# A graph network's first edge stage: the bias as a row of the basis, tanh from PSUM, weighted one-hots on ScalarE, low codes by scalar comparisons

## The chip, the core and the metric

The kernel runs on one core of a Trainium2 chip. The core has TensorE (matmuls, results in PSUM), VectorE, ScalarE, GpSimd and SyncE, and 16 DMA engines. Each engine works through its own queue of instructions, and semaphores order the engines among each other. The metric is the device time of one execution in microseconds.

## What is computed

The kernel computes four graph layers one after the other on 3125 nodes with 128 features and 53125 edges that are sorted by destination. The change lies in the first layer alone. With the edge distances d, sources src and destinations dst that is:

```python
rbf = exp(-(d[:, None] - centers) ** 2 / (2 * width * width))      # 50 centers
cut = 0.5 * (cos(pi * d / 10) + 1) * (d <= 10)
W = (silu(rbf @ fw1 + fb1) @ fw2 + fb2) * cut[:, None]
messages = (h[src] @ pw + pb) * W
agg = segment_sum(messages, dst)
```

The later layers need, for each node, the sum of the features of its neighbours (twice, with different features) and the sum of the edge features that arrive at it, and then four gated layers over all edges.

## The kernel before

The edges are padded to 104 groups of 512, and a group is four tiles of 128 edges. The function `edges_filter_and_counts` is one pass over the groups, and every engine has its own order of work, written out by hand. It does two things at once: it sums the first layer's messages and the edge features by destination, and it builds a table `counts` of how often each source meets each destination, from which later layers' neighbour sums are made by matmuls.

GpSimd runs only `gather_straight`: for each group four indirect DMAs that fetch the rows of the node table for the tile's 128 sources. `rows` has four buffers, and the gathers of group g wait until the multiplication of group g-4 is done:

```python
for g in range(G):
    u = g % U
    wait(pool, s_free, g - U + 1)
    for q in range(T):
        pool.indirect_dma_start(out=rows[:, u, q, :], ...).then_inc(s_rows[u], 16)
```

SyncE loads the distances (copied to 50 partitions) and the edge features. ScalarE makes the basis in two activations (Square, Exp) and, for silu(z) = (z/2)(1 + tanh(z/2)), first the half `half` = z/2 with the halved bias out of PSUM (`halves`, L1750), then `tanh` (L1757) of it. It also moves each of the four count tiles of a group from PSUM into the byte table (`kept`, L1764). TensorE does the first matmul (`up`, L1800), the second (`down`, L1808), the counts (`count`, a product of two one-hots and a carry for a destination that began in the tile before, L1815 and L1818) and the sums by destination (`sums`: edge features times one-hot, L1828, messages times weighted one-hot, L1832).

VectorE does the rest, in this order for a step j: the one-hot of places of group j+1 (`hot`, L1868); the codes of group j+1 (`coded`: four comparisons of the 350 keys with a scalar per partition, L1884, the carry, L1885, and the low codes of all four tiles in one comparison of two broadcast tensors, L1887); the silu product of group j+2 (`hidden`, L1861); the weighted one-hot of group j+1 (`weigh`, one-hot times cutoff, L1875); the bias of the second matmul for group j (L1907), the multiplication by the gathered rows (L1910), and the addition of the sums of group j-2 to the totals (`add`, L1897). The buffers of hidden layer, filter and PSUM are two deep, those of one-hots, codes and rows four deep.

Of the kernel before, what the change touches and what calls it, by code (L numbers as in the profile page):

```python
# [20 lines left out]
ACT = mybir.ActivationFunctionType  # L21
AX_X = mybir.AxisListType.X

P = 128
N = 3125
W = 64
# [9 lines left out]
T = 4  # L36
# [5 lines left out]
R = G // U  # L42
FIRST_SEM = 128
RBF = 50
CUTOFF = 10.0
WIDTH = CUTOFF / RBF * 0.5
LAYERS = 4
# [101 lines left out]
def col(k, i):  # L149
    return k.cols[:, i:i + 1]  # L150
# [1529 lines left out]
def edges_filter_and_counts(nc, k):  # L1680

    with Tensors(nc, k, "e0") as t:
# [1 line left out]
        attr = t.sb("attr", [P, U, T, P])  # L1684
        dist = t.sb("dist", [RBF, 2, GE])
        rbf = t.sb("rbf", [P, 2, GE])
        half = t.sb("half", [P, 2, GE])
        hid = t.sb("hid", [P, 2, GE])
        filt = t.sb("filt", [P, 2, T, P])
        onehot = t.sb("onehot", [P, U, T, W])  # L1690
# [7 lines left out]
        ps_count = [t.ps(f"count{i}") for i in range(2)]  # L1698
        s_clear = t.sem("cleared")
        s_rows, s_dist, s_attr = k.gathered, t.sems("dist", 2), t.sems("attr", U)  # L1700
        s_sq, s_rbf, s_up, s_half, s_tanh, s_hid, s_down, s_biased, s_msg = (
            t.sem(n) for n in ("sq", "rbf", "up", "half", "tanh", "hid", "down", "biased", "msg"))
        s_hot, s_weighted, s_code, s_tile, s_kept, s_sum, s_acc = (
            t.sem(n) for n in ("hot", "weighted", "code", "tile", "kept", "sum", "acc"))
        behind = 2
# [23 lines left out]
        @block.scalar  # L1729
        def _(act):  # L1730
            def squared(j):
                if not j.exists:
                    return
                act.wait_ge(s_dist[j.two], 16 * (j.round * (U // 2) + j.slot // 2 + 1))
                wait(act, s_up, j.g - 1)
                act.activation(rbf[0:RBF, j.two, :], dist[:, j.two, :], ACT.Square, bias=k.minus_centre[0:RBF, :]).then_inc(s_sq, 1)

            def basis(j):
                if not j.exists:
                    return  # L1740
                act.wait_ge(s_sq, j.g + 1)
                act.activation(rbf[0:RBF, j.two, :], rbf[0:RBF, j.two, :], ACT.Exp, scale=-1.0 / (2.0 * WIDTH * WIDTH)).then_inc(s_rbf, 1)

            def halves(j):

                if not j.exists:
                    return
                act.wait_ge(s_up, j.g + 1)
                wait(act, s_hid, j.g - 1)
                act.activation(half[:, j.two, :], ps_hid[j.two][:], ACT.Identity, bias=col(k, COLS["half_fb1"]), scale=0.5).then_inc(s_half, 1)  # L1750

            def tanh(j):
                if not j.exists:
                    return
                act.wait_ge(s_half, j.g + 1)
                wait(act, s_down, j.g - 1)
                act.activation(hid[:, j.two, :], half[:, j.two, :], ACT.Tanh).then_inc(s_tanh, 1)  # L1757

            def kept(j, q):

                at = act.value_load(k.tile_at[0:1, bass.ds(j.g * T + q, 1)], min_val=0, max_val=(NP - 1) * NT)
                act.wait_ge(s_tile, j.g * T + q + 1)
                wait(act, s_kept, j.g * T + q)
                act.activation(k.counts[:, bass.ds(at, KEYS)], ps_count[q % 2][:, 0:KEYS], ACT.Copy).then_inc(s_kept, 1)  # L1764

            act.wait_ge(s_clear, 2)
            squared(At(0, 0))
            basis(At(0, 0))
            squared(At(0, 1))
            basis(At(0, 1))  # L1770
            halves(At(0, 0))
            tanh(At(0, 0))
            squared(At(0, 2))
            basis(At(0, 2))
            halves(At(0, 1))
            tanh(At(0, 1))
            squared(At(0, 3))
            basis(At(0, 3))

            def step(r, u):  # L1780
                j = At(r, u)
                halves(At(r, u, 2))
                kept(j, 0)
                tanh(At(r, u, 2))
                kept(j, 1)
                squared(At(r, u, 4))
                kept(j, 2)
                basis(At(r, u, 4))
                kept(j, 3)

            groups(act, step)

        @block.tensor
        def _(pe):
            def up(j):
                if not j.exists:
                    return
                pe.wait_ge(s_rbf, j.g + 1)
                wait(pe, s_half, j.g - 1)
                pe.matmul(ps_hid[j.two][:], k.fw1[:], rbf[:, j.two, :], start=True, stop=True).then_inc(s_up, 1)  # L1800

            def down(j):
                if not j.exists:
                    return
                pe.wait_ge(s_hid, j.g + 1)
                wait(pe, s_biased, j.g - 1)
                for q in range(T):
                    last = pe.matmul(ps_filt[j.two][:, q * P:(q + 1) * P], hid[:, j.two, q * P:(q + 1) * P], mat(k, MATS["fw2"]), start=True, stop=True)  # L1808
                last.then_inc(s_down, 1)

            def count(j, q, begins):

                pe.wait_ge(s_code, j.g + 1)
                wait(pe, s_kept, j.g * T + q - 1)
                last = pe.matmul(ps_count[q % 2][:, 0:KEYS], low[:, j.slot, q, :], key[:, j.two, q, :], start=True, stop=begins)  # L1815
                if not begins:
                    before, p = (j.slot, q - 1) if q else ((j.slot - 1) % U, T - 1)
                    last = pe.matmul(ps_count[q % 2][:, 0:NT], low[:, before, p, :], carry[:, before, p, :], start=False, stop=True)  # L1818
                last.then_inc(s_tile, 1)

            def sums(j):
                if not j.exists:
                    return
                pe.wait_ge(s_attr[j.slot], 16 * (j.round + 1))
                pe.wait_ge(s_hot, j.g + 1)
                wait(pe, s_acc, j.g - 1)
                for q in range(T):
                    pe.matmul(ps_sum[j.two][:, 0:W], attr[:, j.slot, q, :], onehot[:, j.slot, q, :], start=q == 0, stop=q == T - 1)  # L1828
                pe.wait_ge(s_weighted, j.g + 1)
                pe.wait_ge(s_msg, j.g + 1)  # L1830
                for q in range(T):
                    last = pe.matmul(ps_sum[j.two][:, W:2 * W], filt[:, j.two, q, :], weighted[:, j.slot, q, :], start=q == 0, stop=q == T - 1)  # L1832
                last.then_inc(s_sum, 1)

            warm(pe, k, ps_filt[0])
            up(At(0, 0))
            up(At(0, 1))
            down(At(0, 0))
            up(At(0, 2))
            down(At(0, 1))  # L1840

            def step(r, u):
                j = At(r, u)
                up(At(r, u, 3))
                count(j, 0, isinstance(r, int) and r == 0 and u == 0)
                count(j, 1, False)
                sums(At(r, u, -1))
                count(j, 2, False)
                count(j, 3, False)
                down(At(r, u, 2))  # L1850

            groups(pe, step)
            sums(At(R - 1, U - 1))

        @block.vector
        def _(dve):
            def hidden(j):
                if not j.exists:
                    return
                dve.wait_ge(s_tanh, j.g + 1)  # L1860
                dve.scalar_tensor_tensor(out=hid[:, j.two, :], in0=hid[:, j.two, :], scalar=1.0, in1=half[:, j.two, :],  # L1861
                                         op0=ALU.add, op1=ALU.mult).then_inc(s_hid, 1)

            def hot(j):
                if not j.exists:
# [1 line left out]
                wait(dve, s_sum, j.g - U + 1)  # L1867
                dve.tensor_tensor(onehot[:, j.slot], k.place[:, :, bass.ds(j.g, 1)].broadcast_to([P, T, W]),  # L1868
                                  k.iota[:].unsqueeze(1).broadcast_to([P, T, W]), ALU.is_equal).then_inc(s_hot, 1)

            def weigh(j):
                if not j.exists:
                    return
                dve.wait_ge(s_hot, j.g + 1)
                dve.tensor_tensor(weighted[:, j.slot], onehot[:, j.slot], k.cut[:, bass.ds(j.g * T, T)].unsqueeze(2).broadcast_to([P, T, W]),  # L1875
                                  ALU.mult).then_inc(s_weighted, 1)

            def coded(j):

# [3 lines left out]
                for q in range(T):  # L1883
                    dve.tensor_scalar(key[:, j.two, q, :], k.codes[:], k.key[:, bass.ds(j.g * T + q, 1)], None, ALU.is_equal)  # L1884
                dve.tensor_tensor(carry[:, j.slot], k.carry[:, bass.ds(j.g * T, T)].unsqueeze(2).broadcast_to([P, T, NT]),  # L1885
                                  k.codes[:, 0:NT].unsqueeze(1).broadcast_to([P, T, NT]), ALU.is_equal)
                dve.tensor_tensor(low[:, j.slot], k.low[:, bass.ds(j.g * T, T)].unsqueeze(2).broadcast_to([P, T, P]),  # L1887
                                  k.codes[:, 0:P].unsqueeze(1).broadcast_to([P, T, P]), ALU.is_equal).then_inc(s_code, 1)

            def add(j):  # L1890
                if not j.exists:
# [7 lines left out]
            def step(r, u):  # L1899
# [1 line left out]
                hot(At(r, u, 1))  # L1901
                coded(At(r, u, 1))
                hidden(At(r, u, 2))
                weigh(At(r, u, 1))
                dve.wait_ge(s_down, j.g + 1)
                wait(dve, s_sum, j.g - 1)
                dve.tensor_tensor(filt[:, j.two], ps_filt[j.two][:].rearrange("p (q f) -> p q f", q=T), wide(k, "fb2"), ALU.add).then_inc(s_biased, 1)  # L1907
# [3 lines left out]
                add(At(r, u, -behind))  # L1911

            dve.memset(rbf[:], 0.0).then_inc(s_clear, 1)
            dve.memset(k.counts[:, N * NT:COUNTED], 0).then_inc(s_clear, 1)
            hot(At(0, 0))
            coded(At(0, 0))
            weigh(At(0, 0))
            hidden(At(0, 0))
            hidden(At(0, 1))
            groups(dve, step)  # L1920
# [1227 lines left out]
```

## Time and profile before

| | |
|---|---|
| Median of 3 runs | 3401.32 us (3388.7 to 3402.68) |
| The profiled execution: its time, its span | 3392.65 us, 3390.5 us |
| Busy in the span: TensorE matmul, weight load | 2907.5 us (86%), 2424.6 us (72%) |
| VectorE, GpSimd, ScalarE | 2297.8 us (68%), 2216.4 us (65%), 1621.1 us (48%) |
| Granted TensorE clock, mean | 0.943 |
| The edge stage of the change | from about 57 to 617 us |

The span is the time from the first to the last instruction of one profiled execution. A busy share counts an engine's instructions that work on data. An instruction's idle time is that just before it on its engine, and the view names what ended it; "issue" is idle time in which the engine waited for nothing that the profile shows. PE is TensorE, DVE is VectorE, ACT is ScalarE, POOL is GpSimd. L12 is line 12 of the kernel; a mean in the last column group is in ns.

### The profile page before, as it was taken

The numbers are of one execution on the slowest core, as the hardware profiler recorded it, in microseconds if no ns is written. First come the engines' busy times: TensorE is split into PE (matmuls) and PEld (weight loads), VectorE is DVE, ScalarE is ACT, GpSimd is POOL, SyncE is SP. The second block draws the span as 40 slices with busy tenths as digits, with TensorE's granted clock in tenths as the row PEclk, the third lists the DMA queues.
The fourth block names the chain that finished last, engine by engine and source line by source line (L and its number), as shares of the span: only waits on it lengthen the run. The fifth ranks groups of instructions, "written<-read, shape, count | busy, mean of one in ns | idle before, by whom it ended". The sixth has DMA issues, their size and how long they took to land. (4 is left out here: it accounts for less than half of the span.)

```text
span 3390.5 us, 76065 instructions
## 1 busy us (share of the span) xinstructions
PE 2907.5 (86%) x19027; PEld 2424.6 (72%) x19027; DVE 2297.8 (68%) x5290; ACT 1621.1 (48%) x2830; POOL 2216.4 (65%) x2173
## 2 busy tenths in 40 slices
PE   5888888699997988887799999988888887888885
PEld 3677666444455877877588888768878876888775
DVE  6999988663334555655677777767777776676676
ACT  4777777586653222222344444434333334444443
POOL 5777777232223777776477777467777756777775
PEclk9999999799997999999899999999999988888987
DMA  3444443000004767766699999788888868888884
GB/s 122 125 119 123 122 117 113 13 1 0 10 19 138 219 210 216 214 213 188 215 325 323 324 323 324 244 268 267 260 261 260 258 188 281 266 261 261 260 269 145
DMA packets 432233, 666.69 MB, mean 197 GB/s; under 512 B 70790, under 2 KB 206152, under 8 KB 431897
## 3 DMA queue, kind: packets, MB, share of 16 engines
q1 hardware_dynamic: 338970, 420.29, 37.1%
q0 software_dynamic: 93184, 245.50, 24.9%
q8 instruction: 31, 0.51, 0.1%
q14 instruction: 48, 0.39, 0.0%
HBM read 533.99 MB, written 131.53 MB: 196 GB/s over the span
## 5 line engine op out<-in xcount | busy, mean ns | idle before, releaser
L889 POOL DMA_INDIRECT g_in_rows<-t,g_in_idx x1664 | 1654.8, 994 | 669.8 <-issue 449.4
L2700 ACT ACTIVATE g_in_sig<-g_in_new 128x512 f32<-128x512 f32 x416 | 262.5, 631 | 1179.4 <-DVE g_in_new L2873 1168.6
L2744 PE MATMUL g_in_new<-g_in_dst_rows,g_in_onehot_t 128*128 128x256 f32 x1664 | 542.8, 409 | 85.0 <-ACT g_in_onehot_t L2687 78.0
L1505 POOL DMA_INDIRECT e_in_rows<-t,all_src x416 | 425.4, 1023 | 128.0 <-issue 125.6
L2873 DVE TENSOR_TENSOR g_in_new<-g_in_new,g_in_rows 128x512 f32<-128x512 f32 x416 | 286.1, 688 | 289.3 <-DMA g_in_rows<-t,g_in_idx 254.6
L963 PE MATMUL g_in_sum<-g_in_onehot,g_in_sig 128*128 128x64 f32 x3328 | 453.6, 281 | 0.0
L963 PE MATMUL g_in_sum<-g_in_onehot,g_in_gated 128*128 128x64 f32 x3328 | 431.0, 274 | 14.0 <-DVE gated_in_acc L990 14.0
L2747 PEld LDWEIGHTS g_in_new<-all_mats,g_in_e 128*128 128x128 f32 x2496 | 402.4, 203 | 38.7
L963 PEld LDWEIGHTS g_in_sum<-g_in_onehot,g_in_gated 128*128 128x128 f32 x3328 | 418.8, 197 | 14.8 <-DVE g_in_gated L2877 14.4
L963 PEld LDWEIGHTS g_in_sum<-g_in_onehot,g_in_sig 128*128 128x128 f32 x3328 | 418.8, 197 | 0.0
L2747 PE MATMUL g_in_new<-all_mats,g_in_e 128*128 128x128 f32 x2496 | 403.0, 287 | 0.0
L2744 PEld LDWEIGHTS g_in_new<-g_in_dst_rows,g_in_onehot_t 128*128 128x128 f32 x1664 | 273.0, 201 | 143.2 <-issue 87.1
L2877 DVE TENSOR_TENSOR g_in_gated<-g_in_sig,g_in_rows 128x512 f32<-128x512 f32 x416 | 295.0, 709 | 97.3 <-ACT g_in_sig L2700 83.9
L2678 ACT ACTIVATE g_in_relu<-g_in_new_in,layers_in_shift_edge,layers_in_scale_edge 128x512 f32<-128x512 f32 x416 | 324.0, 802 | 59.8 <-DMA g_in_dst_rows<-t_dst 59.0
L2771 PE MATMUL g_in_t<-all_ident,g_in_new 128*128 128x128 f32 x1248 | 197.9, 282 | 143.5 <-DVE g_in_new L2873 143.0
L944 DVE TENSOR_TENSOR g_in_onehot<-all_place,all_iota 128x256 f32<-128x256 f32 x416 | 173.6, 418 | 199.4 <-PE g_in_sum L963 193.4
L2036 POOL CAST e_in_moving<-counts_in_counts 128x1024 f32<-128x1024 uint8 (+1 forms) x49 | 88.9, 1815 | 286.8 <-PE e_in_sum L2050 238.9
L2771 PEld LDWEIGHTS g_in_t<-all_ident,g_in_new 128*128 128x128 f32 x1248 | 140.2, 142 | 173.0 <-DVE g_in_new L2873 137.2
L1764 ACT ACTIVATE counts_in_counts<-e_in_count 128x350 f32 x416 | 193.2, 464 | 132.2 <-PE e_in_count L1818 128.2
L2024 ACT ACTIVATE e_in_moving<-counts_in_counts 128x1024 f32<-128x1024 uint8 (+3 forms) x119 | 203.6, 1735 | 57.6 <-PE e_in_sum L2050 56.0
L2706 ACT ACTIVATE g_in_new_t<-g_in_t 128x512 f32<-128x512 f32 x312 | 184.3, 591 | 79.8 <-PE g_in_t L2771 69.3
L2848 DVE BATCH_NORM_STATS2 g_in_stat<-g_in_new_t 128x6 f32<-128x512 f32 x312 | 213.5, 684 | 0.0
(248 smaller groups left out, 4755.3 us busy)
## 6 DMA issues: line engine op xcount, KB each, us to landing
g_in_new_in<-new SPq DMA_DIRECT2D x416, 256.0 KB
new<-g_in_new_t SPq DMA_DIRECT2D x312, 256.0 KB
g_in_e_in<-in_attr_t SPq DMA_DIRECT2D x208, 256.0 KB
g_in_e_in<-e SPq DMA_DIRECT2D x208, 256.0 KB
e_in_attr<-in_attr SPq DMA_DIRECT2D x104, 256.0 KB
g_in_rows<-t,g_in_idx POOLq DMA_INDIRECT x1664
g_in_dst_rows<-t_dst SPq DMA_DIRECT2D x832, 32.0 KB
e<-g_in_e SPq DMA_DIRECT2D x104, 256.0 KB
```

The lines of the kernel that those rows point to most:

```text
L889: pool.indirect_dma_start(out=rows[:, u, q, :], out_offset=None, in_=table, in_offset=bass.IndirectOffsetOnAxis(ap=idx[:, u * T + q:u * T ...
L963: last = pe.matmul(ps[:, a * W:(a + 1) * W], tile, self.onehot[:, slot, q, :], start=n == 0, stop=n == len(tiles) - 1)
L1505: pool.indirect_dma_start(out=rows[:, u, q, :], out_offset=None, in_=table, in_offset=bass.IndirectOffsetOnAxis(ap=k.src[:, g * T + q:g * ...
L2024: act.activation(self.moving[:, n % self.SLOTS, 0:of, 0:size(c)], part, ACT.Copy).then_inc(self.s_by_scalar, 1)
L2678: last = act.activation(out[:, j.two, :], values[:, j.slot, :], ACT.Relu, bias=k.shift_edge[:, l:l + 1], scale=k.scale_edge[:, l:l + 1])
L2700: act.activation(sig[:, j.two], new[:, j.two], ACT.Sigmoid).then_inc(s_sig, 1)
L2744: pe.matmul(ps_new[j.two][:, 2 * n * P:2 * (n + 1) * P], onehot_t[:, j.two, n * P:(n + 1) * P], dst_rows[:, j.slot, :], start=True, stop=F ...
L2747: last = pe.matmul(ps_new[j.two][:, q * P:(q + 1) * P], e[:, j.slot, q * P:(q + 1) * P], wC, start=False, stop=q == 2 * n + 1)
L2771: last = pe.transpose(ps_t[j.two][:, q * P:(q + 1) * P], new[:, j.two, q, :], k.ident[:])
L2848: dve.bn_stats(stat4[:, j.slot, :], new_t[:, j.slot, 0:ELAST if j.last else GE]).then_inc(s_bn, 1)
L2873: dve.tensor_tensor(new[:, j.two], edge_terms, rows[:, u, :, 0:P], ALU.add).then_inc(s_new, 1)
L2877: dve.tensor_tensor(gated[:, j.two], sig[:, j.two], rows[:, u, :, P:2 * P], ALU.mult).then_inc(s_gated, 1)
```

## The change

The first layer's bias becomes a row of the first matmul. Row 64 of the weight `fw1` holds the bias, row 64 of the basis is set to one, and a copy `half_fw1` of the weight, halved once at the start of the stage, is what TensorE uses. The PSUM tile of the first matmul so holds z/2 itself. `halves` and its buffer go; `tanh` and the silu product read that PSUM tile, and TensorE's next first matmul into the tile waits for the product in place of the half. The weighted one-hots move from VectorE (one product of 128x256 for a group) to ScalarE (four copies of 128x64 with a scale per partition), at the end of ScalarE's step. The low codes are made by four comparisons of 128x128 with a scalar per partition where one comparison of two broadcast tensors of 128x512 made them. At the start VectorE sets the row of ones and halves the weight, and ScalarE waits for both.

```diff
+BIAS_ROW = 64
...
-        half = t.sb("half", [P, 2, GE])
+        half_fw1 = t.sb("half_fw1", [P, P])
...
-            def halves(j):
-
-                if not j.exists:
-                    return
-                act.wait_ge(s_up, j.g + 1)
-                wait(act, s_hid, j.g - 1)
-                act.activation(half[:, j.two, :], ps_hid[j.two][:], ACT.Identity, bias=col(k, COLS["half_fb1"]), scale=0.5).then_inc(s_half, 1)
-
             def tanh(j):
                 if not j.exists:
                     return
-                act.wait_ge(s_half, j.g + 1)
+                act.wait_ge(s_up, j.g + 1)
                 wait(act, s_down, j.g - 1)
-                act.activation(hid[:, j.two, :], half[:, j.two, :], ACT.Tanh).then_inc(s_tanh, 1)
+                act.activation(hid[:, j.two, :], ps_hid[j.two][:], ACT.Tanh).then_inc(s_tanh, 1)
+
+            def weigh(j):
+                if not j.exists:
+                    return
+                act.wait_ge(s_hot, j.g + 1)
+                for q in range(T):
+                    last = act.activation(weighted[:, j.slot, q, :], onehot[:, j.slot, q, :], ACT.Copy, scale=k.cut[:, bass.ds(j.g * T + q, 1)])
+                last.then_inc(s_weighted, 1)
...
-            act.wait_ge(s_clear, 2)
+            act.wait_ge(s_clear, 4)
...
             def step(r, u):
                 j = At(r, u)
-                halves(At(r, u, 2))
                 kept(j, 0)
                 tanh(At(r, u, 2))
                 kept(j, 1)
...
                 kept(j, 3)
+                weigh(At(r, u, 1))
...
-                wait(pe, s_half, j.g - 1)
-                pe.matmul(ps_hid[j.two][:], k.fw1[:], rbf[:, j.two, :], start=True, stop=True).then_inc(s_up, 1)
+                wait(pe, s_hid, j.g - 1)
+                pe.matmul(ps_hid[j.two][:], half_fw1[:], rbf[:, j.two, :], start=True, stop=True).then_inc(s_up, 1)
...
-                dve.scalar_tensor_tensor(out=hid[:, j.two, :], in0=hid[:, j.two, :], scalar=1.0, in1=half[:, j.two, :],
+                dve.scalar_tensor_tensor(out=hid[:, j.two, :], in0=hid[:, j.two, :], scalar=1.0, in1=ps_hid[j.two][:],
                                          op0=ALU.add, op1=ALU.mult).then_inc(s_hid, 1)
...
-            def weigh(j):
-                if not j.exists:
-                    return
-                dve.wait_ge(s_hot, j.g + 1)
-                dve.tensor_tensor(weighted[:, j.slot], onehot[:, j.slot], k.cut[:, bass.ds(j.g * T, T)].unsqueeze(2).broadcast_to([P, T, W]),
-                                  ALU.mult).then_inc(s_weighted, 1)
...
-                dve.tensor_tensor(low[:, j.slot], k.low[:, bass.ds(j.g * T, T)].unsqueeze(2).broadcast_to([P, T, P]),
-                                  k.codes[:, 0:P].unsqueeze(1).broadcast_to([P, T, P]), ALU.is_equal).then_inc(s_code, 1)
+                for q in range(T):
+                    last = dve.tensor_scalar(low[:, j.slot, q, :], k.codes[:, 0:P], k.low[:, bass.ds(j.g * T + q, 1)], None, ALU.is_equal)
+                last.then_inc(s_code, 1)
...
-                weigh(At(r, u, 1))
...
             dve.memset(rbf[:], 0.0).then_inc(s_clear, 1)
+            dve.wait_ge(s_clear, 1)
+            dve.memset(rbf[BIAS_ROW:BIAS_ROW + 1], 1.0).then_inc(s_clear, 1)
+            dve.tensor_scalar(half_fw1[:], k.fw1[:], 0.5, None, ALU.mult).then_inc(s_clear, 1)
             dve.memset(k.counts[:, N * NT:COUNTED], 0).then_inc(s_clear, 1)
...
-        "fw1": np.concatenate([a["L0_gnn_fw1"], np.zeros((P - RBF, P), np.float32)]),
+        "fw1": np.concatenate([a["L0_gnn_fw1"], np.zeros((BIAS_ROW - RBF, P), np.float32), a["L0_gnn_fb1"].reshape(1, P),
+                               np.zeros((P - BIAS_ROW - 1, P), np.float32)]),
```

Left out of the diff: the semaphore `s_half`, and the lines ahead of the loops that call `halves` and `weigh` for the first groups in the same way.

## Rows read from the trace of the kernel before

**Rows 1.** Windows: length, busy us by engine (instructions), granted clock, DMA share, GB/s.

```profile
core 0: us, PE busy (x) PEld busy (x) DVE busy (x) ACT busy (x) POOL busy (x), PEclk, DMA share, GB/s
75.00:175.00 100.00, 88.30 (x668) 70.25 (x668) 90.18 (x236) 77.31 (x157) 76.44 (x78) 1.00 0.41 120
...
450.00:550.00 100.00, 83.81 (x623) 66.43 (x623) 83.34 (x219) 72.79 (x147) 77.90 (x73) 0.98 0.40 114
```

**Rows 2.** One line's view, the gathers: ns min/median/max, first and last start; waits.

```profile
L1505 POOL DMA_INDIRECT e_in_rows<-t,all_src x416: 940/945/2074, 56.6 to 607.6; - x139
...
  issue: 125.6, 408
  DVE e_in_filt L1910: 2.4, 8
...
  DVE e_in_filt L1910: 17.4, 14
```

**Rows 3.** Timeline of GpSimd at the start: start us, us, instruction, idle before.

```profile
61.10 0.94 POOL L1505 DMA_INDIRECT e_in_rows<-t,all_src  x1 [0.30 <-issue]
...
78.51 0.94 POOL L1505 DMA_INDIRECT e_in_rows<-t,all_src  x1 [0.30 <-issue]
```

**Rows 4.** Timeline of VectorE: first, 70th and last multiplication by the rows.

```profile
75.37 0.69 DVE L1910 TENSOR_TENSOR e_in_filt<-e_in_filt,e_in_rows 128x512 f32<-128x512 f32 x1
...
426.47 0.69 DVE L1910 TENSOR_TENSOR e_in_filt<-e_in_filt,e_in_rows 128x512 f32<-128x512 f32 x1
...
611.20 0.69 DVE L1910 TENSOR_TENSOR e_in_filt<-e_in_filt,e_in_rows 128x512 f32<-128x512 f32 x1 [4.25 <-DMA e_in_rows<-t,all_src]
```

**Rows 5.** Groups of the stage on ScalarE: busy us, mean ns, idle before.

```profile
L1764 ACT ACTIVATE counts_in_counts<-e_in_count 128x350 f32 x416 | 193.2, 464 | 132.2 <-PE e_in_count L1818 128.2 <-ACT counts_in_counts L1764 1.4 <-PE e_in_count L1815 1.2
...
L1750 ACT ACTIVATE e_in_half<-e_in_hid,all_cols 128x512 f32<-128x512 f32 x104 | 71.0, 683 | 4.3 <-PE e_in_hid L1800 3.2
L1757 ACT ACTIVATE e_in_hid<-e_in_half 128x512 f32<-128x512 f32 x104 | 64.7, 622 | 0.1
```

**Rows 6.** Groups on ScalarE over the span: two narrow shapes of other stages.

```profile
L2715 ACT ACTIVATE g_in_node_ah<-all_x_rows,g_in_shift_node,g_in_scale_node 128x64 f32<-128x64 f32 x4 | 1.7, 424 | 0.0
...
L1944 ACT ACTIVATE n_in_tanh<-n_in_half 128x64 f32<-128x64 f32 x1 | 0.3, 256 | 0.0
```

**Rows 7.** Timeline of one group in the middle of the stage, VectorE and ScalarE.

```profile
336.67 0.97 DVE L1884 TENSOR_SCALAR e_in_key_onehot<-all_codes,all_key 128x350 bf16<-128x350 f16 x4
...
337.17 0.46 ACT L1764 ACTIVATE counts_in_counts<-e_in_count 128x350 f32 x1 [0.77 <-PE e_in_count L1818]
...
337.56 0.25 DVE L1885 TENSOR_TENSOR e_in_carry_onehot<-all_carry,all_codes 128x100 bf16<-128x100 f16 x1
337.73 0.68 DVE L1887 TENSOR_TENSOR e_in_low_onehot<-all_low,all_codes 128x512 bf16<-128x512 f16 x1
...
338.33 0.68 DVE L1861 SCALAR_TENSOR_TENSOR e_in_hid<-e_in_hid,e_in_half 128x512 f32<-128x512 f32 x1
...
338.93 0.41 DVE L1875 TENSOR_TENSOR e_in_weighted<-e_in_onehot,all_cut 128x256 f32<-128x256 f32 x1
...
339.26 0.68 DVE L1907 TENSOR_TENSOR e_in_filt<-e_in_filt,all_wide_rows 128x512 f32<-128x512 f32 x1
```

**Rows 8.** Timeline of GpSimd in the middle of the stage.

```profile
297.38 2.07 POOL L1505 DMA_INDIRECT e_in_rows<-t,all_src  x1 [0.30 <-issue]
...
336.81 0.97 POOL L1505 DMA_INDIRECT e_in_rows<-t,all_src  x1 [0.30 <-issue]
338.09 2.07 POOL L1505 DMA_INDIRECT e_in_rows<-t,all_src  x1 [0.30 <-issue]
```

**Rows 9.** Timeline at the start: first memset, first exponential, first matmul.

```profile
56.14 0.91 DVE L1913 MEMSET e_in_rbf<- 128x1024 f32 x1 [5.45 <-PEq L136]
...
60.63 0.63 ACT L1742 ACTIVATE e_in_rbf<-e_in_rbf 50x512 f32<-50x512 f32 x1
...
64.71 1.88 PE L1800 MATMUL e_in_hid<-e_in_rbf,all_fw 128*128 128x512 f32 x4
```

More of the change, by code:

```diff
@@ L1700, in edges_filter_and_counts @@
         s_rows, s_dist, s_attr = k.gathered, t.sems("dist", 2), t.sems("attr", U)
-        s_sq, s_rbf, s_up, s_half, s_tanh, s_hid, s_down, s_biased, s_msg = (
-            t.sem(n) for n in ("sq", "rbf", "up", "half", "tanh", "hid", "down", "biased", "msg"))
+        s_sq, s_rbf, s_up, s_tanh, s_hid, s_down, s_biased, s_msg = (
+            t.sem(n) for n in ("sq", "rbf", "up", "tanh", "hid", "down", "biased", "msg"))
         s_hot, s_weighted, s_code, s_tile, s_kept, s_sum, s_acc = (
@@ L1742, in basis, with tanh @@
                 act.activation(rbf[0:RBF, j.two, :], rbf[0:RBF, j.two, :], ACT.Exp, scale=-1.0 / (2.0 * WIDTH * WIDTH)).then_inc(s_rbf, 1)
-            def halves(j):
+            def tanh(j):
                 if not j.exists:
@@ L1748, in halves @@
                 act.wait_ge(s_up, j.g + 1)
-                wait(act, s_hid, j.g - 1)
-                act.activation(half[:, j.two, :], ps_hid[j.two][:], ACT.Identity, bias=col(k, COLS["half_fb1"]), scale=0.5).then_inc(s_half, 1)
-            def tanh(j):
+                wait(act, s_down, j.g - 1)
+                act.activation(hid[:, j.two, :], ps_hid[j.two][:], ACT.Tanh).then_inc(s_tanh, 1)
+            def weigh(j):
                 if not j.exists:
                     return
-                act.wait_ge(s_half, j.g + 1)
-                wait(act, s_down, j.g - 1)
-                act.activation(hid[:, j.two, :], half[:, j.two, :], ACT.Tanh).then_inc(s_tanh, 1)
+                act.wait_ge(s_hot, j.g + 1)
+                for q in range(T):
+                    last = act.activation(weighted[:, j.slot, q, :], onehot[:, j.slot, q, :], ACT.Copy, scale=k.cut[:, bass.ds(j.g * T + q, 1)])
+                last.then_inc(s_weighted, 1)
             def kept(j, q):
@@ L1770, in _ @@
             basis(At(0, 1))
-            halves(At(0, 0))
             tanh(At(0, 0))
@@ L1774, in _ @@
             basis(At(0, 2))
-            halves(At(0, 1))
             tanh(At(0, 1))
@@ L1778, in _ @@
             basis(At(0, 3))
+            weigh(At(0, 0))
             def step(r, u):
                 j = At(r, u)
-                halves(At(r, u, 2))
                 kept(j, 0)
@@ L1916, in _ @@
             coded(At(0, 0))
-            weigh(At(0, 0))
             hidden(At(0, 0))
```

## The prediction

> **What bounds the kernel now.** The change touches one stage, the first pass over the edges: from about 57 us to 617 us of a span of 3390.5 us. I read that stage from outside in: first its busy shares, then the engine that is never released by another, then the engine that the change relieves.
>
> The busy shares mislead here. VectorE is busy 90 us of 100 early in the stage, TensorE 88, ScalarE 77, GpSimd only 76 [rows 1]. By that table VectorE is the bound and whatever is taken from it is gained. The view of the gather line says otherwise. GpSimd issues 416 indirect gathers (four for each of 104 groups), the first at 56.6 us, the last at 607.6 us. Its 125.6 us of idle time are put down to "issue", 408 times, so 0.31 us before each gather, and not to anybody else. The 2.4 us in eight pieces that are put down to VectorE are the same 0.3 us each [rows 2]. So GpSimd runs without a stop for (607.6 - 56.6) / 415 = 1.328 us a gather, 5.31 us a group.
>
> VectorE would be faster than that. Its multiplications by the gathered rows (L1910) lie at 75.37 and, 69 groups on, at 426.47 us: 5.09 us a group [rows 4]. It starts late: the first group's last gather ended at 61.10 + 0.94 = 62.04 us [rows 3], 13.3 us before the multiplication used it. That lead melts by 5.31 - 5.09 = 0.22 us a group. After some 60 groups it is near what a gather needs to land, and from then on VectorE waits for the rows: 17.4 us in 14 waits [rows 2], the last of them, 4.25 us, ahead of the last multiplication, at 611.20 us [rows 4]. The busy table shows the same: VectorE falls from 90 to 83 us in 100 late in the stage while GpSimd goes from 76 to 78 [rows 1].
>
> Can VectorE ever hold GpSimd back? A gather into a buffer waits for the multiplication four groups earlier. The first gather of the fifth group starts at 78.51 us [rows 3]; the multiplication that frees its buffer ends at 75.37 + 0.69 = 76.06 us [rows 4]. The room is 2.45 us at its smallest, at the start, and grows as the lead melts. So the end of the stage is: start of the gathers, plus 416 times 1.328 us, plus the last landing and what hangs on it. The change touches none of the gathers' instructions.
>
> **The change part by part, per group.**
>
> *VectorE, weights.* The product of one-hot and cutoff (L1875, 0.41 us) goes; the next instruction started 0.33 us behind it [rows 7]: -0.33 us.
>
> *VectorE, low codes.* One 128x512 comparison (L1887), 0.60 us from start to start [rows 7], becomes four of 128x128 against a per-partition scalar. No row has this shape. The nearest is L1884, the same operation with 350 elements: four in 0.89 us (336.67 to 337.56), 0.22 each [rows 7]. With fewer elements the new ones cost at most that, 0.89 in all; at least in proportion to the elements, 0.22 x 128 / 350 = 0.08, 0.33 in all. Against 0.60 that is -0.27 to +0.29; with a fixed part in every instruction the middle is likeliest, 0. That these comparisons do not get cheaper at all is well possible.
>
> *VectorE, silu product.* It reads PSUM in place of SBUF for one operand. L1861 takes 0.68 us now, and L1907, as wide and with an operand in PSUM, 0.68 us too [rows 7]: 0.
>
> VectorE's work is 90.18 / 100 x 5.09 = 4.59 us a group now [rows 1, 4], afterwards 4.0 to 4.6, all under 5.31.
>
> *ScalarE.* The half of the hidden layer (L1750, 683 ns) goes. The tanh (L1757, 622 ns from SBUF) reads PSUM: at most as long as L1750, which reads PSUM with a bias, so 0 to +0.06 us [rows 5]. New are four copies of 128x64 with a scale per partition. Narrow activations elsewhere took 256 ns without such an operand and 424 ns with two [rows 6]: 1.02 to 1.70 us for four, I take 1.36. ScalarE's work is 77.31 / 100 x 5.09 = 3.94 us a group [rows 1, 4]; afterwards 3.94 - 0.68 + 0.03 + 1.36 = 4.65, between 4.3 and 5.0. That is cover from GpSimd's 5.31; beyond it each 0.1 us would cost 104 x 0.1 = 10 us. Queued behind the copies is the next group's first move of counts (L1764), for whose buffer TensorE waits. The gap that this move now spends waiting for TensorE, 0.77 us [rows 7], lies right behind L1750, so there is 0.68 + 0.77 = 1.45 us for 1.36.
>
> *Waits.* TensorE's first matmul of group g+2 now waits until the product of group g has read PSUM, where it waited for the half. That product already releases the second matmuls of group g, which stand ahead of it in TensorE's queue, so it adds nothing. The loop hidden product, bias, second matmul, first matmul, count, counts moved, tanh, product loses the 0.33 us of the weights and gains at most 0.06.
>
> *Start.* VectorE gets a second memset, of one partition but as many columns as the one that takes 0.91 us [rows 9], and a small scaling, and ScalarE now waits for both: about 1.2 us. But the basis that TensorE's first matmul reads was made at 60.63 + 0.63 = 61.26 us, and that matmul began at 64.71 us [rows 9]: 3.4 us of room, and the halving behind the matmul is gone: 0.
>
> *End.* The last gather, its landing, the multiplication at 611.20 us and the sums behind it are as before: 0, at most 1 us either way.
>
> *Gathers.* What remains is whether VectorE's new instructions make a gather longer. A gather over the four comparisons of L1884 (336.81 us) took 0.97 against 0.94 us [rows 2, 8]: +0.03 for 0.89 us of such comparisons. The new four are about 0.6 us: +0.02 us a group, 2 us in 104. The lower end is 0. The upper end: all that the gathers take beyond the shortest pace, 1.328 - (0.94 + 0.31) = 0.08 us x 416 = 33 us, is caused by L1884, and the new ones do it once more: +33 us. I take +2, because the long gathers of 2.07 us come at 297.38 and 338.09 us [rows 8], at one spacing of 40.7 us, eight groups of VectorE's work, which shows no instruction that comes once in eight; and at 338.09 us VectorE had left the comparisons of L1884 0.4 us before [rows 7].
>
> Sum: 3392.65 us (the profiled execution's own time, 2.15 more than its span) + 2 = 3394.7 us. The median of the three runs shown, 3401.32 us, lies 8.7 us above that execution, and the lowest run 4 below. I forecast 3398 us, about midway between the sum and the sum over the median.
>
> **The rivals.**
>
> *The new comparisons hold up the gathers (slower).* Place: GpSimd's 416 gathers. Price: up to +33 us, 3426 us; it decides against me from 0.16 us a group on. For it: the two engines run together all through the stage, and the gather at 336.81 us was longer. Against: by 0.03 us, and half of all gathers take 945 ns or less while the shortest takes 940 [rows 2], though a group's comparisons run for 0.89 of 5.09 us. Chance 7 in 100. The Trainium skill ("SBUF — State Buffer", section "Who interferes with whom") speaks for this rival: VectorE's comparison with a scalar can enter a mode in which it holds the port pair that GpSimd shares, and then the other side blocks fully until the instruction ends. By that rule each new instruction could hold a gather for its whole length, four times 0.15 us in 104 groups, an estimate of 62 us from that page and the lengths above, 3455 us. The trace bears it out only weakly: the same kind of instruction is there 416 times already, for 0.22 us each, 92 us in all, and all gathers together have 33 us to spare for every cause.
>
> *VectorE is the bound after all (faster).* Then 0.33 us x 104 = 34 us are gained, 3358 us. For it: 90% busy. Against: no gather waits for it. Chance 3 in 100. Of the same size: the removed two-tensor instructions were what lengthened the gathers, up to 33 us back, 3360 us; 3 in 100.
>
> *ScalarE becomes the bound (slower).* If a narrow copy takes as long as the 128x350 one, 464 ns [rows 5], four make 1.86 us and the group 5.2 us of work, with TensorE's waits above 5.31: some +10 us, 3405 us. Chance 5 in 100, most of it within the bound of no change.
>
> **How the numbers follow.** Mine 82 in 100. Half a per cent, 17 us, is about what a measurement of this kernel tells from no change: the runs shown spread over 14 us. My own case alone is 3388 to 3404 us. The range takes in ScalarE's rival and the smaller half of the first one: 3384 to 3416 us. Faster by over 0.5%: the two gains, 0.06. Slower by over 0.5%: two thirds of the first rival and a little of ScalarE's and of chance, 0.08. Same 0.86.
>
> **What would show it.** Right: the gather line starts at 56.6 us and its last at 607 to 610 us, with idle time by "issue" alone; VectorE's wait for the rows grows, since its free pace of 4.76 us a group eats the lead of 13.3 us in 24 groups and then waits 0.55 us in each of 80, about 44 us where it was 17.4; the four new comparisons take 0.33 to 0.89 us, the four copies 1.0 to 1.7. Wrong: gathers whose median leaves 945 ns, or a last gather after 615 us (the first rival), gathers that wait for VectorE or a ScalarE that leaves no gap (ScalarE's), or a last gather before 600 us (the gains).

## The result, and the profile after

The changed kernel takes 3380.34 us (median of 5, 3376.34 to 3385.86) where the kernel before, beside it, takes 3400.85 us: a ratio of 0.9944, interval 0.9927 to 0.9961. It is faster by 0.56%, some 19 us. No change was forecast as the likeliest case, 3398 us, and the result lies just outside the range of 3384 to 3416 us.

The windows of the kernel after, as in [rows 1]:

```profile
core 0: us, PE busy (x) PEld busy (x) DVE busy (x) ACT busy (x) POOL busy (x), PEclk, DMA share, GB/s
75.00:175.00 100.00, 94.98 (x709) 75.26 (x708) 89.80 (x289) 88.65 (x227) 76.53 (x78) 0.99 0.43 125
...
450.00:550.00 100.00, 88.68 (x675) 70.58 (x674) 85.30 (x278) 85.42 (x219) 76.17 (x79) 1.00 0.42 124
```

ScalarE is busy 89 us in 100 early on where it was 77. VectorE is not idler by this table, because the same window now holds more groups (4.81 us a group from the second multiplication to the 31st, worked out from their starts). GpSimd's share has hardly moved (early 76.5 where it was 76.4, late 76.2 where it was 77.9), and again it is the wrong row to stop at: a gather that is held up counts as busy. The view of the gather line shows what moved, beside [rows 2]:

```profile
L1506 POOL DMA_INDIRECT e_in_rows<-t,all_src x416: 940/944/1459, 56.8 to 589.1; - x139
...
  issue: 127.4, 414
  DVE e_in_filt L1903: 0.6, 2
...
  DVE e_in_filt L1903: 30.3, 47
```

The first gather starts at 56.8 us (56.6 before), the last at 589.1 us where it was 607.6: (589.1 - 56.8) / 415 = 1.283 us a gather, not 1.328. The shortest and the median gather are what they were, 940 and 944 ns, and the idle time ahead of each is too. Gone are the long ones: the longest is 1459 ns, not 2074. Summed over the 416 gathers, what they take above 944 ns was 32.7 us and is 14.1 us: 18.6 us less. The end of the stage, in the timeline of VectorE (the last multiplication and the last addition), follows it:

```profile
592.64 0.69 DVE L1903 TENSOR_TENSOR e_in_filt<-e_in_filt,e_in_rows 128x512 f32<-128x512 f32 x1 [4.23 <-DMA e_in_rows<-t,all_src]
...
597.67 0.29 DVE L1891 TENSOR_TENSOR all_x_and_h<-all_x_and_h,e_in_sum 128x128 f32 x1 [3.10 <-PE e_in_sum L1832]
```

The last addition of the kernel before, in the same view:

```profile
616.24 0.29 DVE L1897 TENSOR_TENSOR all_x_and_h<-all_x_and_h,e_in_sum 128x128 f32 x1 [3.10 <-PE e_in_sum L1832]
```

After the change it starts 597.67 - 589.1 = 8.6 us behind the last gather's start, before it 616.24 - 607.6 = 8.6 us. The stage gained what the gathers gained. The profiled span, 3382.7 against 3390.5 us, shows less. What follows the stage is the same code in all kernels of this document, and from the stage's end to the span's end their fourteen profiled executions take between 2773 and 2786 us.

**Where the gathers lost their time.** Both traces answer it. In [rows 7] and [rows 8] lies one case: the gather at 338.09 us begins inside the comparison of low codes (L1887, 337.73 to 338.41). The product (L1861) and the weights (L1875) follow without a gap, to 338.93 + 0.41 = 339.34 us, and only then comes the bias (L1907), which takes one of its operands from PSUM. The gather ends at 338.09 + 2.07 = 340.16 us, 0.82 us behind the weights. In the kernel after, a stretch of GpSimd and VectorE:

```profile
333.08 1.02 POOL L1506 DMA_INDIRECT e_in_rows<-t,all_src  x1 [0.30 <-issue]
...
333.38 0.77 DVE L1881 TENSOR_SCALAR e_in_low_onehot<-all_codes,all_low 128x128 bf16<-128x128 f16 x4
...
334.40 0.94 POOL L1506 DMA_INDIRECT e_in_rows<-t,all_src  x1 [0.30 <-issue]
...
335.58 0.69 DVE L1861 SCALAR_TENSOR_TENSOR e_in_hid<-e_in_hid 128x512 f32<-128x512 f32 x1 [1.43 <-ACT e_in_hid L1750]
335.64 0.94 POOL L1506 DMA_INDIRECT e_in_rows<-t,all_src  x1 [0.30 <-issue]
...
336.90 0.71 DVE L1903 TENSOR_TENSOR e_in_filt<-e_in_filt,e_in_rows 128x512 f32<-128x512 f32 x1
...
338.02 0.42 DVE L1868 TENSOR_TENSOR e_in_onehot<-all_place,all_iota 128x256 f32<-128x256 f32 x1
338.14 1.12 POOL L1506 DMA_INDIRECT e_in_rows<-t,all_src  x1 [0.30 <-issue]
```

The gather at 335.64 us begins inside the product, which now reads PSUM: 0.94 us, the full pace. The one at 338.14 us begins inside the one-hot of places (L1868), which compares two SBUF tensors and ends at 338.44 us: the gather ends at 339.26 us, again 0.82 us behind it. These are no chance picks. In the fourteen traces of this document 607 gathers last over 0.15 us longer than 944 ns, and 591 of them end 0.81 to 0.83 us behind the end of a VectorE instruction with two tensors in SBUF. (The other 16 are the first gather of each trace, beside a memset, and two in c3_no_two_sbuf.) An unheld gather takes 0.94 us, so it needs something 0.94 - 0.82 = 0.12 us after its start that it does not get while VectorE runs an instruction with two tensors in SBUF. That this is a read of SBUF is argued; no row names it.

The table sorts the gathers that begin after 60 us by the instruction that VectorE runs 0.1 us after the gather's start (where two overlap, the later one). It gives their count and by how many ns in the mean they last longer than 944, worked out from the traces, those of experiments too. A scalar per partition is not counted as a tensor.

| VectorE runs | its tensors | before | after | other kernel |
|---|---|---|---|---|
| low codes, one comparison | two SBUF | 27: +676 | | in four, a4_low_four_tensor: 61: +428 |
| low codes by a scalar | one SBUF | | 45: +7 | |
| silu product | two SBUF, then one and PSUM | 32: +151 | 60: 0 | |
| multiplication by rows | two SBUF | 48: +82 | 46: +98 | from PSUM, c3_no_two_sbuf: 53: 0 |
| one-hot of places | two SBUF | 10: +129 | 51: +93 | by a scalar, b4_hot_scalar: 52: +5 |
| keys by a scalar, 350 wide | one SBUF | 96: +37 | 80: +55 | |
| filter bias | one SBUF and PSUM | 85: 0 | 44: 0 | |
| weights | two SBUF | 1: +233 | | a1_low 23: +149 |
| addition to the totals | one SBUF and PSUM | | 18: 0 | |
| nothing | | 114: 0 | 69: -1 | |
| added instruction | two SBUF / one SBUF | | | b2_extra_two_sbuf 73: +292 / b3_extra_one_sbuf 49: +18 |

### The profile page after: what moved, and what is told of

Its sections match the earlier page's. It is cut to its first block and busy times, and to the rows that moved or that the text cites. A ratio compares the mean times of both kernels' runs of the same rounds, so it can differ in the third digit from the quotient of the medians.

```text
span 3382.7 us, 76845 instructions
## 1 busy us (share of the span) xinstructions
PE 2913.8 (86%) x19027; PEld 2427.2 (72%) x19027; DVE 2265.8 (67%) x5500; ACT 1653.4 (49%) x3142; POOL 2204.8 (65%) x2173
## 5 line engine op out<-in xcount | busy, mean ns | idle before, releaser
L1506 POOL DMA_INDIRECT e_in_rows<-t,all_src x416 | 406.8, 978 | 128.0 <-issue 127.4
L2872 DVE TENSOR_TENSOR g_in_gated<-g_in_sig,g_in_rows 128x512 f32<-128x512 f32 x416 | 287.6, 691 | 97.5 <-ACT g_in_sig L2695 84.6
```

Of the source, the lines that this page charges most:

```text
L1506: pool.indirect_dma_start(out=rows[:, u, q, :], out_offset=None, in_=table, in_offset=bass.IndirectOffsetOnAxis(ap=k.src[:, g * T + q:g * ...
L2872: dve.tensor_tensor(gated[:, j.two], sig[:, j.two], rows[:, u, :, P:2 * P], ALU.mult).then_inc(s_gated, 1)
```

## The experiments

Three theories stand against each other: **operands** (a gather is held by VectorE's instructions with two SBUF tensors), **pace** (the time follows VectorE's work and its loop), and **own beat** (the long gathers, 40.7 us apart, are GpSimd's own upkeep). Each kernel was timed in turns with the kernel before. In the table, "last gather" is its start, "lost" the sum above 944 ns, "end" that of the last addition, all of the profiled execution.

| kernel | ratio to before, interval | last gather | lost | end |
|---|---|---|---|---|
| before | | 607.6 | 32.7 | 616.5 |
| after | 0.9944 (0.9927 to 0.9961) | 589.1 | 14.1 | 598.0 |
| a1_low | 0.9962 (0.9947 to 0.9977) | 585.7 | 10.7 | 605.2 |
| a2_psum | 0.9955 (0.9939 to 0.9971) | 583.9 | 9.3 | 597.8 |
| a3_weigh | 1.0007 (0.9994 to 1.0019) | 611.0 | 36.9 | 619.9 |
| a4_low_four_tensor | 1.0064 (1.0048 to 1.0080) | 626.3 | 52.3 | 635.6 |
| b1_after_low_tt | 0.9971 (0.9956 to 0.9986) | 599.0 | 24.4 | 607.9 |
| b2_extra_two_sbuf | 1.0040 (1.0026 to 1.0054) | 614.6 | 40.8 | 623.9 |
| b3_extra_one_sbuf | 1.0009 (0.9998 to 1.0020) | 594.3 | 20.0 | 609.5 |
| b4_hot_scalar | 0.9963 (0.9949 to 0.9977) | 587.6 | 13.9 | 596.8 |
| c1_no_weigh_move | 0.9962 (0.9948 to 0.9975) | 582.5 | 8.7 | 596.5 |
| c2_bias_in_psum | 1.0078 (1.0059 to 1.0097) | 625.8 | 7.7 | 641.5 |
| c3_no_two_sbuf | 0.9925 (0.9905 to 0.9945) | 579.0 | 5.0 | 589.2 |
| c4_changed_again | 0.9946 (0.9926 to 0.9966) | 589.6 | 14.2 | 598.5 |

**One part alone.** a1_low puts this one hunk into the kernel before:

```diff
-                dve.tensor_tensor(low[:, j.slot], k.low[:, bass.ds(j.g * T, T)].unsqueeze(2).broadcast_to([P, T, P]),
-                                  k.codes[:, 0:P].unsqueeze(1).broadcast_to([P, T, P]), ALU.is_equal).then_inc(s_code, 1)
+                for q in range(T):
+                    last = dve.tensor_scalar(low[:, j.slot, q, :], k.codes[:, 0:P], k.low[:, bass.ds(j.g * T + q, 1)], None, ALU.is_equal)
+                last.then_inc(s_code, 1)
```

> The kernel before with the low codes alone as four comparisons with a scalar. Theory of operands: a gather that begins while VectorE is inside an instruction with two SBUF tensors is held until such instructions end. In the trace of before 76 gathers begin inside L1887 and last 275 ns over 944 ns on average, 21 us in all; that goes, and part comes back because gathers then drift into the silu product and the weights, which are still there: 8 to 20 us faster, the gathers of 2.07 us gone. Theory of pace: the time follows VectorE's work; that grows by 0.75 - 0.60 = 0.15 us a group: 0 to 16 us slower. Theory of GpSimd's own beat: the long gathers stay, 0.

It is 13 us faster (0.38% of 3399), in the middle of what operands gives, with more work on VectorE; pace and own beat fall. (The 76 gathers expected to change are counted by their start; by the table's rule, 0.1 us later, they are 27, with 18 us.) The view of its gathers:

```profile
L1505 POOL DMA_INDIRECT e_in_rows<-t,all_src x416: 940/947/1133, 56.8 to 585.7; - x139
...
  issue: 128.0, 416
```

No gather waits for anybody, and the last starts 3 us before that of the changed kernel. But the stage ends 19.5 us behind it: nobody waits for rows any more, and VectorE, at 5.10 us a group from the 31st multiplication to the 71st, is the bound (between 200 and 560 us it waits 2.8 us for the tanh and for no other engine).

a2_psum takes the bias row and the PSUM operands alone: `half` goes, the rest is as before.

> The kernel before with the bias row, the tanh and the product from PSUM alone; weights and low codes as before. Operands: the product has one SBUF tensor left, so the run of low codes, product, weights is cut in the middle and a gather is held 0.7 us at most where it was 1.13: 5 to 12 us faster. Pace: VectorE's work is the same, the loop with ScalarE loses one activation: 0 to 5 us faster. Own beat: 0, the gathers of 2.07 us stay.

It is 0.0045 x 3399 = 15 us faster, more than operands gave. I had counted only the shorter hold. The timeline shows the rest: with a free pace of 5.06 us a group VectorE is hardly slower than four unheld gathers (4 x 1.25 = 5.0), so the gathers stay at the same places of the group:

```profile
303.30 1.11 DVE L1874 TENSOR_SCALAR e_in_key_onehot<-all_codes,all_key 128x350 bf16<-128x350 f16 x4
...
303.98 1.01 POOL L1506 DMA_INDIRECT e_in_rows<-t,all_src  x1 [0.30 <-issue]
...
304.50 0.68 DVE L1877 TENSOR_TENSOR e_in_low_onehot<-all_low,all_codes 128x512 bf16<-128x512 f16 x1
...
305.21 0.69 DVE L1851 SCALAR_TENSOR_TENSOR e_in_hid<-e_in_hid 128x512 f32<-128x512 f32 x1
305.30 0.94 POOL L1506 DMA_INDIRECT e_in_rows<-t,all_src  x1 [0.30 <-issue]
...
305.81 0.42 DVE L1865 TENSOR_TENSOR e_in_weighted<-e_in_onehot,all_cut 128x256 f32<-128x256 f32 x1
306.15 0.68 DVE L1897 TENSOR_TENSOR e_in_filt<-e_in_filt,all_wide_rows 128x512 f32<-128x512 f32 x1
...
306.55 0.94 POOL L1506 DMA_INDIRECT e_in_rows<-t,all_src  x1 [0.31 <-issue]
...
307.77 0.29 DVE L1887 TENSOR_TENSOR all_x_and_h<-all_x_and_h,e_in_sum 128x128 f32 x1 [0.21 <-issue]
307.80 0.94 POOL L1506 DMA_INDIRECT e_in_rows<-t,all_src  x1 [0.30 <-issue]
```

Four gathers in a group begin in the keys (303.98), the product from PSUM (305.30), the bias (306.55) and the addition (307.80). The low codes (304.50) and the weights (305.81) lie between them and hold nobody. So it goes nearly throughout: by the table's rule 102, 94, 99 and 66 of the 416 gathers lie in those four, 8 in the low codes. These 8 lose 2.5 us, where 18.2 us were lost in the same instruction before. So the larger part of this gain is that gathers seldom meet the low codes any more, and not that the product itself lets them through.

a3_weigh moves the weights alone, with the `weigh` of the diff on ScalarE.

> The kernel before with the weights alone moved to ScalarE. Operands: the run loses its last 0.34 us, 2 to 8 us faster, and the longest gathers fall from 2.07 to about 1.7 us. Pace: 0.33 us a group less on VectorE, 34 us faster. Own beat: 0.

It changes nothing. That is clear against pace, which wanted 34 us, and below the 2 to 8 us of operands: the longest gather falls to 1729 ns as expected, but more gathers now begin in the product (40, +271). A faster VectorE alone gains nothing here.

**Kind or number of instructions.** a4_low_four_tensor cuts the low codes of the kernel before in four, but keeps both operands as tensors:

```diff
+                for q in range(T):
+                    last = dve.tensor_tensor(low[:, j.slot, q, :], k.low[:, bass.ds(j.g * T + q, 1)].broadcast_to([P, P]), k.codes[:, 0:P], ALU.is_equal)
+                last.then_inc(s_code, 1)
```

> The kernel before with the low codes in four instructions of 128x128 that still compare two SBUF tensors. Operands: the four follow one another without a gap, so the hold is as long as before: within 5 us of no change, gathers of about 2 us still there. If it is the number of instructions that lets gathers through, it is as fast as the low codes by a scalar alone. Pace: VectorE's work grows by about 0.2 us a group, 0 to 20 us slower.

It is 22 us slower where a1_low, with as many instructions of the same width, is 13 us faster. So it is not the number of instructions that lets gathers through. The four lie 0.20 us apart and so take 0.8 us to the product where one took 0.6; the run of two-tensor instructions is longer, and the gathers lose 52.3 us:

```profile
L1505 POOL DMA_INDIRECT e_in_rows<-t,all_src x416: 940/955/2282, 55.8 to 626.3; - x139
```

I had expected no change, and had overlooked the longer hold.

**Back and forth from the changed kernel.** b1_after_low_tt undoes the low codes' hunk in it.

> The changed kernel with the low codes again as one comparison of two SBUF tensors. Operands: gathers that begin in it are held up to 0.6 us; slower than the changed kernel by 8 to 20 us, so about the time of the kernel before or up to 12 us faster. Pace: VectorE's work shrinks by 0.15 us a group, 0 to 16 us faster than the changed kernel.

It loses about half of the gain: its gathers lose 24.4 us, 10.2 of them in the low codes. That speaks against pace, since VectorE has less to do. It is also not better than a2_psum, which differs from it only in the weights on VectorE: by the table's rule its gathers meet the low codes 27 times, and those of a2_psum 8 times.

b2_extra_two_sbuf and b3_extra_one_sbuf add one instruction, behind the codes of each group, into a tile that nobody reads:

```diff
 b2
+                dve.tensor_tensor(extra[:, j.two], wide(k, "fb2"), wide(k, "pb"), ALU.add)
 b3
+                dve.tensor_reduce(extra[:, j.two, 0, 0:1], k.wide[:, 0:T * P], AX_X, ALU.max)
```

> The changed kernel with one more VectorE instruction in each group, 128x512 with two SBUF tensors, whose result nobody reads. Operands: it holds the gathers that begin in it, 10 to 30 us slower than the changed kernel and slower than the next run, which has as long an instruction with one SBUF tensor. Pace: as slow as the next run.

> The changed kernel with one more VectorE instruction in each group, a maximum over 512 columns, with one SBUF tensor, whose result nobody reads. Operands: the gathers are as in the changed kernel, within 8 us of it, unless VectorE's group, then about 5.1 us, becomes the bound. Pace: 0.6 us x 104 = 62 us slower than the changed kernel.

The intervals of the two do not touch, as operands says, and b2 is 0.0095 x 3398 = 32 us slower than the changed kernel, a little past its 10 to 30. In b2 the added instruction holds what begins in it:

```profile
303.25 0.68 DVE L1898 TENSOR_TENSOR e_in_extra<-all_wide_rows 128x512 f32<-128x512 f32 x1
303.41 1.34 POOL L1506 DMA_INDIRECT e_in_rows<-t,all_src  x1 [0.30 <-issue]
303.85 0.68 DVE L1862 SCALAR_TENSOR_TENSOR e_in_hid<-e_in_hid 128x512 f32<-128x512 f32 x1
```

It runs to 303.93 us, the gather to 304.75: 0.82 us. In b3 gathers begin in the added instruction 49 times, for 18 ns each. Yet b3 is 0.0064 x 3398 = 22 us slower than the changed kernel, past the 8 us of operands, since its exception came true: the last gather is at 594.3, but the stage ends 15 us behind it, with no wait for rows. VectorE's 5.2 us a group is then the bound. The trace does not show all of the 22 us: in it the stage ends 609.5 - 598.0 = 11.5 us later than in the changed kernel, and the execution it was taken from, 3388.98 us, was the fastest of twelve (median 3398.29). Where the rest lies stays open. Pace, with 62 us, is far off.

b4_hot_scalar makes the one-hot of places by a scalar too.

> The changed kernel with the one-hot of places too as four comparisons with a scalar. Operands: in the trace of after 34 gathers begin in that instruction and last 141 ns too long, 4.8 us in all: 2 to 5 us faster than the changed kernel. Pace: four instructions in place of one, about 0.3 us a group more, up to 30 us slower.

This is a miss: there is no gain that can be told. The one-hot's loss went from 4.7 to 0.3 us, but the keys' rose from 4.4 to 6.4 and the multiplication's from 4.5 to 6.3. Which instruction a gather meets depends on the beat of the two engines, and curing one moved the meetings to others.

**Further.** c1_no_weigh_move leaves the weights on VectorE in the changed kernel.

> The changed kernel with the weights back on VectorE: bias row and PSUM operands, low codes by a scalar. Operands: no low codes and no product hold a gather any more, the weights and the multiplication do, so the last gather begins near 587 us as in the two single parts; but VectorE has 0.33 us a group more than in the changed kernel, and where it is the slower engine the stage ends 10 to 20 us behind the last gather. Within 8 us of the changed kernel. Pace: 34 us slower than the changed kernel.

It comes out as operands said, and is not told apart from c4_changed_again beside it. Its last gather starts 7 us sooner than there, but the stage ends 14.0 us behind it, since VectorE takes 5.08 us a group. (The profiled execution, 3375.05 us, lies 8 us under this kernel's median.)

c2_bias_in_psum writes the filter's bias in place into PSUM:

```diff
-                wait(pe, s_biased, j.g - 1)
+                wait(pe, s_msg, j.g - 1)
...
-                dve.tensor_tensor(filt[:, j.two], ps_filt[j.two][:].rearrange("p (q f) -> p q f", q=T), wide(k, "fb2"), ALU.add).then_inc(s_biased, 1)
+                terms = ps_filt[j.two][:].rearrange("p (q f) -> p q f", q=T)
+                dve.tensor_tensor(terms, terms, wide(k, "fb2"), ALU.add).then_inc(s_biased, 1)
...
-                dve.tensor_tensor(filt[:, j.two], filt[:, j.two], rows[:, u], ALU.mult).then_inc(s_msg, 1)
+                dve.tensor_tensor(filt[:, j.two], terms, rows[:, u], ALU.mult).then_inc(s_msg, 1)
```

> The changed kernel with the filter's bias added in place in PSUM, so that the multiplication by the rows reads PSUM and one SBUF tensor; TensorE's second matmul two groups on then waits for that multiplication and not for the bias. Operands: the 4.5 us that gathers lose in the multiplication go, 2 to 8 us faster than the changed kernel if the loop holds its pace; the loop gets 0.7 us longer, from about 4.7 to 5.4 us a group, and if that counts, 10 to 30 us slower.

The gathers lose 7.7 us only, and yet it is the slowest: the loop takes 5.5 us a group, VectorE holds GpSimd by the buffers of `rows`, and the cost against c4_changed_again, 3422.9 - 3377.8 = 45 us, passes the 30 us expected. What ended GpSimd's idle time:

```profile
  issue: 99.8, 321
  DVE e_in_filt L1904: 72.1, 95
```

VectorE's own work does not fill that loop: between 200 and 560 us it waits 43.1 us for the tanh, 66 times.

c3_no_two_sbuf takes the bias out (its sums are then wrong) and multiplies straight from PSUM, with the one-hot by a scalar.

> The changed kernel without the filter's bias (left out, so the sums lack it), the multiplication straight from PSUM, and the one-hot of places by a scalar: of VectorE's instructions only the carry has two SBUF tensors. Operands: gathers at 944 ns but for what comparisons with a scalar add, some 5 us in all, so the last gather begins near 56 + 415 x 1.25 + 5 = 580 us; 8 to 12 us faster than the changed kernel. Pace: VectorE loses 0.7 us a group, 70 us faster than the changed kernel.

```profile
L1506 POOL DMA_INDIRECT e_in_rows<-t,all_src x416: 940/944/1227, 55.8 to 579.0; - x139
```

The last gather was worked out as 580 us and is at 579.0; 5 us lost were expected and are. It is 7 us faster than c4_changed_again (3370.7 and 3377.8), one short of the 8 to 12: about the floor that the gathers set where next to nothing holds them. That is no version of the kernel, and of the others none beats the changed one.

> The changed kernel itself once more, on the chip of the three runs beside it, so that they can be compared with it: 0.9944 of before, within 0.002.

Its ratio is 0.9946: the result repeats.

## Why the prediction was wrong

**The bound was right.** GpSimd's gathers set the end, before and after; nothing that VectorE was relieved of moved it (a3_weigh), and the end lies 8.6 us behind the last gather in both kernels.

**The step that failed is "Gathers".** It took the pace of 1.328 us as GpSimd's own and asked only whether the new instructions would add to it: +2 us. It measured -18.6 us. The removed low codes and the product with both operands in SBUF had cost, by the table, 18.2 and 4.8 us of the 32.7. Part of that came back, since more gathers now meet the one-hot of places (1.3 us lost before, 4.7 after). I had named this as a gain, "the removed two-tensor instructions were what lengthened the gathers, up to 33 us back", and gave it 3 in 100. The sign that I set for it, a last gather before 600 us, came: 589.1. What the page cited there ("SBUF — State Buffer" of the Trainium skill, "Who interferes with whom") says of the scalar comparisons I weighed at length; its other sentence, that a VectorE instruction with two SBUF inputs contends with a GpSimd instruction that reads SBUF, I did not. The trace agrees with that one, if a gather, whose row numbers lie in SBUF, is such an instruction: +676 ns beside the low codes with two SBUF tensors, 0 beside the bias with one.

**The reason I gave against it was false.** I argued that long gathers come 40.7 us apart, eight groups, and no instruction of VectorE comes once in eight. But two trains with periods of 5.09 us and 1.25 us meet at the same place only now and then. From the gather at 297.38 to that at 338.09 us VectorE does eight groups, 8 x 5.09 = 40.7 us, and GpSimd starts 31 gathers, which at 1.25 us each and with the 2.0 us that they lose take as long. A period that none of the instructions has can be the beat of two. And "VectorE had left the comparisons of L1884 0.4 us before" was true and looked at the wrong instruction: the next row of the same group [rows 7], L1887, was running.

**The first rival**, that comparisons with a scalar hold the gathers up, is refuted in size: the new ones, 128 wide, cost 45 gathers 7 ns each, 0.3 us in all, and those of 350 cost 37 to 55 ns a gather before and after.

**The other terms.** The four comparisons take 77.5 / 104 = 0.75 us a group (0.33 to 0.89 forecast), dearer by 0.15 than what they replace, so that part's gain is none of VectorE's time. The rest of the stage's groups, with mean ns of one:

```profile
L1881 DVE TENSOR_SCALAR e_in_low_onehot<-all_codes,all_low 128x128 bf16<-128x128 f16 x416 | 77.5, 269 | 0.0
...
L1861 DVE SCALAR_TENSOR_TENSOR e_in_hid<-e_in_hid 128x512 f32<-128x512 f32 x104 | 70.7, 680 | 19.8 <-ACT e_in_hid L1750 18.0
...
L1757 ACT ACTIVATE e_in_weighted<-e_in_onehot,all_cut 128x64 f32<-128x64 f32 x416 | 109.4, 337 | 0.0
...
L1750 ACT ACTIVATE e_in_hid<-e_in_hid 128x512 f32<-128x512 f32 x104 | 61.6, 592 | 2.3 <-PE e_in_hid L1800 2.3
```

The product from PSUM takes 680 ns, as forecast no longer. A narrow copy takes 337 ns, between the 256 and 424 taken as bounds, and four take 109.4 / 104 = 1.05 us with their overlap. The tanh from PSUM is faster than from SBUF, 592 against 622 ns [rows 5], where I had 0 to +0.06 us. ScalarE did not become the bound. Waits of VectorE for the rows rose from 17.4 to 30.3 us, not to 44, since the gathers got faster too.

What brings the gain, then: the PSUM operand of the product (0.45% alone) and the scalar form of the low codes (0.38% alone), of 0.56% together. How much falls to the product itself and how much to the places where the gathers then lie is not told apart. The move of the weights brings nothing by itself. Once the gathers run nearly unheld, VectorE's 5.1 us a group is the next bound, close behind (a1_low, c1_no_weigh_move).

## What to carry to other kernels

Before the pace of a saturated engine is taken as its own, sort its instructions by what the other engines run when each begins: a minimum nearly equal to the median, and a long tail, were here the sign that another engine held it. Where GpSimd gathers beside VectorE, an operand in PSUM or a scalar per partition can be worth more than fewer or shorter instructions, and two engines with almost equal periods make each part's gain depend on the others, so parts are tried singly and together.

## What the runs showed of the hardware

A held gather ended 0.82 us behind the end of a two-SBUF instruction (338.09 and 317.51 us before, 338.14 after, 303.41 in b2_extra_two_sbuf, and the 591 counted above). A run of such instructions can hold one gather through three of them (1.13 us at 338.09; in a4_low_four_tensor a run of low codes, product and weights holds one for 1.34 us), but does not always: the gather at 317.51 us began in the same comparison, 0.14 us after its start and not 0.36, and was let through at that comparison's end, although the product followed at once. In the timeline of the kernel before:

```profile
317.37 0.68 DVE L1887 TENSOR_TENSOR e_in_low_onehot<-all_low,all_codes 128x512 bf16<-128x512 f16 x1
...
317.51 1.36 POOL L1505 DMA_INDIRECT e_in_rows<-t,all_src  x1 [0.30 <-issue]
...
317.97 0.69 DVE L1861 SCALAR_TENSOR_TENSOR e_in_hid<-e_in_hid,e_in_half 128x512 f32<-128x512 f32 x1
```

It took 1.36 us, to 318.87; the comparison ended at 318.05. What decides between the two stays open.

One tensor in SBUF and a scalar per partition is not wholly free for the gathers either: beside the comparisons of 350 they lasted 16 to 72 ns longer in the mean of each of the fourteen traces, at most 0.28 us (c3_no_two_sbuf). These comparisons start 0.22 us apart; no run has a long one, so what a single long comparison with a scalar would do to a gather is not shown.
